# Layer 1's attention in eight tasks of 256 queries instead of four of 512

**Profile.** One profiled execution on the slowest core, in us unless ns is written; L12 is line 12 of the kernel. 1 busy time (PEld: TensorE's weight loads), 2 busy tenths in 40 slices (PEclk: granted clock), 3 DMA queues, 4 the chain that ended last, 5 costly groups with the idle time before them and its releaser, 6 DMA issues.

```text
span 413.5 us, 6595 instructions; the slowest of 8 cores (407.1 to 413.5 us)
## 1 busy us (share of the span) xinstructions
PE 344.6 (83%) x2661; PEld 195.7 (47%) x2661; DVE 250.2 (60%) x431; ACT 163.4 (40%) x218; POOL 78.1 (19%) x150
## 2 busy tenths in 40 slices
PE   0699957999899899989979999993977499999934
PEld 0345534444334343436757775582453245544623
DVE  1746697888889983162326723433359578884374
ACT  1153412556656569761101132200420247679022
POOL 4638260041101023230130200001000000000074
PEclk9999986999999999998989999996896699999958
DMA  6243000010001502009564300000020000000001
GB/s 185 59 97 103 2 3 2 4 31 15 18 2 39 158 15 57 15 10 256 119 181 137 114 0 2 0 2 0 0 52 0 2 2 3 3 2 3 2 1 51
DMA packets 14908, 18.07 MB, mean 44 GB/s; under 512 B 4269, under 2 KB 10221, under 8 KB 14878
## 3 DMA queue, kind: packets, MB, share of 16 engines
q1 hardware_dynamic: 13214, 15.48, 13.6%
q0 software_dynamic: 1664, 2.17, 2.1%
HBM read 15.22 MB, written 0.66 MB: 38 GB/s over the span
## 4 chain that ended last, share of the span: by engine, by line
PE 65%; DVE 13%; ACT 8%; DMA 5%; issue 5%; POOL 3%; SPq 1%; POOLq 0%; DVEq 0%; ACTq 0%
PE psum L1052 11%; DVE tops L1096 8%; PE psum L1455 8%; PE psum L855 8%; PE psum L1039 7%; PE psum L995 6%; ACT prob L1073 6%; PE psum L1018 5%; PE psum L872 4%; PE psum L1473 4%; PE psum L900 4%; PE psum L1258 3%; DMA x<-in_x 2%; DMA inverses<-den 2%; POOL rstd L476 2%
## 5 line engine op out<-in xcount | busy, mean ns | idle before, releaser
L1096 DVE TENSOR_REDUCE tops<-psum 128x2 f32<-128x1024 f32 (+3 forms) x120 | 132.9, 1150 | 23.6 <-PE psum L1018 23.2
L1073 ACT ACTIVATE prob<-psum 128x1024 f32<-128x1024 f32 (+3 forms) x128 | 110.3, 893 | 92.4 <-PE psum L1039 91.3
L1052 PE MATMUL psum<-prob,val 128*32 128x512 f32 (+7 forms) x640 | 61.8, 466 | 0.9 <-ACT prob L1073 0.9
L1018 PE MATMUL psum<-kT,qT 64*128 64x512 f32 (+3 forms) x288 | 59.9, 441 | 2.8 <-DVE tops L1096 1.7
L1039 PE MATMUL psum<-qT,kT 64*128 64x512 f32 (+7 forms) x320 | 57.1, 396 | 2.4 <-DVE tops L1096 1.5
L475 POOL TENSOR_SCALAR shifted<-moments 128x1 f32<-128x1 f32 (+2 forms) x23 | 5.3, 230 | 189.7 <-DVE moments L462 189.2
L995 PE MATMUL psum<-later_keys,eyes 64*128 64x256 bf16 (+2 forms) x288 | 29.1, 282 | 10.3 <-DVE tops L1096 4.8
L995 PE MATMUL psum<-earlier_queries,eyes 64*128 64x128 bf16 (+2 forms) x384 | 27.9, 225 | 10.0 <-DMA qT<-topT 6.8
L1018 PEld LDWEIGHTS psum<-kT,qT 64*128 64x128 f32 x288 | 28.7, 205 | 15.4 <-ACT prob L1073 6.1
L1358 ACT ACTIVATE prob<-psum 128x256 f32<-128x256 f32 x22 | 8.5, 384 | 66.7 <-PE psum L1455 66.7
L855 PE MATMUL psum<-normT,w_qkv 128*128 128x512 f32 (+1 forms) x64 | 32.3, 642 | 2.3 <-ACT normT L795 2.3
(11 more groups left out here) (115 smaller groups left out, 416.9 us busy)
## 6 DMA issues: line engine op xcount, KB each, us to landing
prob<-in_w_in SPq DMA_DIRECT2D x14, 256.0 KB, 3.4
prob<-in_w_down SPq DMA_DIRECT2D x14, 128.0 KB, 3.9
w_qkv<-in_w_qkv SPq DMA_DIRECT2D x2, 768.0 KB, 7.8
w_qkv<-in_w_in SPq DMA_DIRECT2D x6, 256.0 KB, 4.7
x<-in_x SPq DMA_DIRECT2D x2, 512.0 KB, 6.7
norm<-heads POOLq DMA_DIRECT2D x32, 32.0 KB, 1.8
scratch<-in_w_down SPq DMA_DIRECT2D x8, 128.0 KB, 4.8
normT<-inverses POOLq DMA_DIRECT2D x4, 256.0 KB, 5.1
```

The lines of the kernel that those rows point to most:

```text
L1018: last = nc.tensor.matmul(psum[:, slot_bank(s) + half, (a - a0) * keys:(a - a0 + 1) * keys], qT[halves[half], g, qc, a, j * P:(j + 1) * P] ...
L1052: last = nc.tensor.matmul(accs[h * VW:(h + 1) * VW, k % 2, q0 - qc * C:C], val[:, g, kb, h * VW:(h + 1) * VW], prob[:, v % PROBS, h // 2, ...
L1073: nc.scalar.activation(prob[:, v % PROBS, a0:a0 + per, :, 0:q1 - q0].rearrange("p a h q -> p h a q"), psum[:, slot_bank(s):slot_bank(s) + ...
L1096: nc.vector.reduce_max(tops[:, k, 0 if masked else 1, :, a0:a0 + per, j], psum[:, slot_bank(s):slot_bank(s) + 2, 0:per * keys] .rearrange( ...
```

**Timings so far.**

| | before |
|---|---|
| time, median of 3 runs (us) | 414.59 (414.47 to 414.71) |
| profiled execution's own time (us) | 415.3 |
| its span, slowest core (core 1) | 413.5 |
| spans of the 8 cores | 407.1 to 413.5 |
| TensorE busy in the span | 344.6 (83%) |
| VectorE busy | 250.2 (60%) |
| ScalarE busy | 163.4 (40%) |
| layer 1's maxima, scores and values (us from the span's start) | about 307 to 382 |

**Task.**

```python
scores = jnp.einsum('bqhd,bkhd->bhqk', q, k) * scale
bias = slopes[:, None, None] * rel[None, :, :]
scores = jnp.where(causal[None, None], scores + bias[None], jnp.finfo(scores.dtype).min)
attn = jax.nn.softmax(scores, axis=-1)
out = jnp.einsum('bhqk,bkhd->bqhd', attn, v).reshape(B, S, H)
return out @ w_proj + b_proj
```

**Patch.** Layer 1's tasks become a head group with two of its four query tiles. The first task of a group has queries 0 to 255 and sees 4 blocks of keys, the second has queries 256 to 511 and sees 8. Both add their values side by side in one bank of sums, which is read once a group as before. The rows of maxima of a task are 16, not 32, in four stores, not two. In `plan`, four weights of layer 1 are other numbers. Layer 0 keeps its tasks.

```diff
-EARLY_MAXIMA, EARLY_SCORES, SCORES_WEIGHT, VALUES_AT = (1.2, 0.58), (1.2, 0.31), (0.62, 1.1), (0.54, -0.07)
+EARLY_MAXIMA, EARLY_SCORES, SCORES_WEIGHT, VALUES_AT = (1.2, 1.2), (1.2, 1.77), (0.62, 0.43), (0.54, 0.13)
...
+Task = namedtuple("Task", "g qc first end")
+
+def groups_of(layer):
+    return [(g, qc) for qc in range(query_columns(layer) // C) for g in range(NG)]
+
 def tasks_of(layer):
-    return [(g, qc) for qc in range(query_columns(layer) // C) for g in range(NG)]
-
-def blocks_of(layer, qc):
-    if layer:
-        return [(kb, kb * OWN, C, OWN) for kb in range(TB)]
-    return [(kb, max(kb * P, qc * C), (qc + 1) * C, P if kb * P >= qc * C else 0) for kb in range(CT * (qc + 1))]
+    tiles = CT // (1 + layer)
+    return [Task(g, qc, first, first + tiles) for g, qc in groups_of(layer) for first in range(0, CT, tiles)]
+
+def blocks_of(layer, task):
+    step, diagonal = (OWN, OWN) if layer else (P, P)
+    q0, q1 = (task.qc * CT + task.first) * P, (task.qc * CT + task.end) * P
+    return [(kb, max(kb * step, q0), q1, diagonal if kb * step >= q0 else 0) for kb in range(q1 // step)]
...
+def top_pieces(task):
+    rows = MAX_PARTS * GH * (task.end - task.first)
+    pieces = 2 if task.end - task.first == CT else 2 * PAIRS
+    return rows, pieces, rows // pieces
...
-                for half in range(2):
-                    at = ROWS * half + MAX_ROW
-                    sp.dma_start(qT[at:at + MAX_PARTS, g, qc],
-                                 topT[half * TOP_ROWS // 2:(half + 1) * TOP_ROWS // 2, k % 2, :])\
-                        .then_inc(top_arrived[k % 2], 16)
+                for piece in range(pieces):
+                    at = ROWS * (2 * piece // pieces) + MAX_ROW
+                    pairs = slice(0, PAIRS) if pieces == 2 else slice(piece % PAIRS, piece % PAIRS + 1)
+                    sp.dma_start(qT[at:at + MAX_PARTS, g, qc, pairs, first * P:end * P],
+                                 topT[piece * size:(piece + 1) * size, k % 2, :]).then_inc(top_arrived[k % 2], 16)
...
                 for h in range(GH):
-                    last = nc.tensor.matmul(accs[h * VW:(h + 1) * VW, k % 2, q0 - qc * C:C],
+                    last = nc.tensor.matmul(accs[h * VW:(h + 1) * VW, m % 2, q0 - qc * C:q1 - qc * C],
                                             val[:, g, kb, h * VW:(h + 1) * VW], prob[:, v % PROBS, h // 2, h % 2, 0:q1 - q0],
-                                            start=b == 0, stop=b == len(blocks_of(layer, qc)) - 1, skip_group_check=True)
+                                            start=b == 0, stop=b == len(blocks_of(layer, task)) - 1, skip_group_check=True)
```

More of the change, by code:

```diff
@@ L98, in query_columns, with score_units @@
     return S if layer == 0 else S // SHARERS
+Task = namedtuple("Task", "g qc first end")
+def groups_of(layer):
+    return [(g, qc) for qc in range(query_columns(layer) // C) for g in range(NG)]
 def tasks_of(layer):
-    return [(g, qc) for qc in range(query_columns(layer) // C) for g in range(NG)]
-def blocks_of(layer, qc):
-    if layer:
-        return [(kb, kb * OWN, C, OWN) for kb in range(TB)]
-    return [(kb, max(kb * P, qc * C), (qc + 1) * C, P if kb * P >= qc * C else 0) for kb in range(CT * (qc + 1))]
+    tiles = CT // (1 + layer)
[4 more added lines that the diff above has]
+    return [(kb, max(kb * step, q0), q1, diagonal if kb * step >= q0 else 0) for kb in range(q1 // step)]
 def pairs_together(columns):
     return PAIRS if 2 * columns <= C else 1
-def score_units(layer, qc):
+def score_units(layer, task):
     units = []
-    for n, (_, q0, q1, _) in enumerate(blocks_of(layer, qc)):
+    for n, (_, q0, q1, _) in enumerate(blocks_of(layer, task)):
         per = pairs_together(q1 - q0)
@@ L124, in score_units, with maximum_units @@
     return units
-def maximum_units(layer, qc):
+def maximum_units(layer, task):
     units = []
-    for j in range(CT):
-        end = (CT * qc + j + 1) * P if layer == 0 else (j + 1) * SHARERS * P
+    for j in range(task.first, task.end):
+        end = (CT * task.qc + j + 1) * P if layer == 0 else (j + 1) * SHARERS * P
         for k0 in range(0, end, C):
@@ L136, in maximum_units, with unmasked_tiles @@
     return units
-def unmasked_tiles(layer, qc):
-    return sorted({j for masked, _, _, j, _, _ in maximum_units(layer, qc) if not masked})
+def unmasked_tiles(layer, task):
+    return sorted({j for masked, _, _, j, _, _ in maximum_units(layer, task) if not masked})
+def top_pieces(task):
+    rows = MAX_PARTS * GH * (task.end - task.first)
+    pieces = 2 if task.end - task.first == CT else 2 * PAIRS
+    return rows, pieces, rows // pieces
 def masked_keys(layer):
@@ L156, in __init__ @@
     def __init__(self, layer):
-        self.layer, self.tasks = layer, tasks_of(layer)
+        self.layer, self.tasks, groups = layer, tasks_of(layer), groups_of(layer)
+        self.sums_of = [groups.index((task.g, task.qc)) for task in self.tasks]
         self.pe = self.act = self.dve = 0.0
@@ L176, in maximum @@
     def maximum(self, s):
-        masked, _, per, _, _, keys = maximum_units(self.layer, self.tasks[s[1]][1])[s[2]]
+        masked, _, per, _, _, keys = maximum_units(self.layer, self.tasks[s[1]])[s[2]]
         return self.pairs_cost(per, keys, masked * masked_keys(self.layer)), 2 * per * keys / 0.96e3 + 0.165
     def score(self, s):
-        unit = score_units(self.layer, self.tasks[s[1]][1])[s[2]][s[3]]
-        _, q0, q1, diagonal = blocks_of(self.layer, self.tasks[s[1]][1])[unit[0]]
+        unit = score_units(self.layer, self.tasks[s[1]])[s[2]][s[3]]
+        _, q0, q1, diagonal = blocks_of(self.layer, self.tasks[s[1]])[unit[0]]
         return self.pairs_cost(unit[2], q1 - q0, diagonal), 2 * unit[2] * (q1 - q0) * 0.84e-3 + 0.17
@@ L196, in values_start @@
     def values_start(self, b):
-        before = self.left.get(b[0] - 2, 0.0 if b[0] < 2 else NEVER) if b[1] == 0 else 0.0
+        m = self.sums_of[b[0]]
+        before = self.left.get(m - 2, 0.0 if m < 2 else NEVER) if b[1] == 0 else 0.0
         return max(self.pe, self.ready[b] + BACK, before + BACK)
@@ L231, in step @@
         elif s[0] == "V":
-            _, q0, q1, _ = blocks_of(self.layer, self.tasks[k][1])[s[2]]
+            _, q0, q1, _ = blocks_of(self.layer, self.tasks[k])[s[2]]
             start = self.values_start(s[1:])
@@ L235, in step @@
             self.from_values = True
-            self.used[s[1:]] = self.sums[k] = self.pe + 0.2
+            self.used[s[1:]] = self.sums[self.sums_of[k]] = self.pe + 0.2
         elif s[0] == "P":
@@ L260, in plan @@
     maxima, scores, values, turns, outs = [], [], [], [], []
-    for k, (g, qc) in enumerate(tasks):
-        maxima += [("M", k, i) for i in range(len(maximum_units(layer, qc)))] + [("F", k)]
-        scores += [("E", k, n, i) for n, units in enumerate(score_units(layer, qc)) for i in range(len(units))]
+    for k, task in enumerate(tasks):
+        maxima += [("M", k, i) for i in range(len(maximum_units(layer, task)))] + [("F", k)]
+        scores += [("E", k, n, i) for n, units in enumerate(score_units(layer, task)) for i in range(len(units))]
     while maxima or scores or values or turns or outs:
@@ L288, in plan @@
         c.step(s)
-        qc = tasks[s[1]][1]
-        if s[0] == "E" and s[3] == len(score_units(layer, qc)[s[2]]) - 1:
+        task = tasks[s[1]]
+        if s[0] == "E" and s[3] == len(score_units(layer, task)[s[2]]) - 1:
             values.append(("V", *s[1:3]))
@@ L293, in plan @@
                 c.step(p)
-        if s[0] == "V" and s[2] == len(blocks_of(layer, qc)) - 1:
-            outs.append(("O", s[1]))
+        if s[0] == "V" and s[2] == len(blocks_of(layer, task)) - 1 and task.end == CT:
+            outs.append(("O", c.sums_of[s[1]]))
             if layer == 1 and s[1] == len(tasks) - 1:
@@ L346, in sandwich @@
             prob=sb("prob", [P, PROBS, PAIRS, 2, C]),
-            tops=sb("tops", [P, most, 2, 2, PAIRS, CT]),
-            rest=sb("rest", [P, most, 2, PAIRS * CT]),
+            tops=sb("tops", [P, most, 2, GH * CT]),
+            rest=sb("rest", [P, most, GH * CT]),
             topp=sb("topp", [P, most, TOP_ROWS]),
@@ L930, in attend @@
     accs = psum[:, 6:8, :]
-    tasks = tasks_of(layer)
+    tasks, groups = tasks_of(layer), groups_of(layer)
+    sums_of = [groups.index((task.g, task.qc)) for task in tasks]
     steps, slot_of, before = plan(layer)
@@ L940, in attend @@
                                             for name in ("top_arrived", "sums_arrived", "dens_left"))
-    heads_at = [k % 2 if layer == 0 else k for k in range(len(tasks))]
+    heads_at = [m % 2 if layer == 0 else m for m in range(len(groups))]
+    pieces = top_pieces(tasks[0])[1]
     ring_no, unit_no, block_no = {}, {}, {}
@@ L953, in attend @@
                 block_no[s[1:3]] = len(block_no)
-    block_end = {k: sum(len(blocks_of(layer, tasks[i][1])) for i in range(k + 1)) for k in range(len(tasks))}
```

(80 more changed lines are left out.)

**Estimate beforehand.** TensorE was taken as the limit once layer 1's scores flow. Start gain, split blocks, block starts and transposes summed as -7 + 2.0 + 1.6 + 1.1 = -2.3 us, perhaps -1 more at the end: 411.3 us, range 408.3 to 415.2.

**Outcome.** Change in run time: +3.0%.

| | before | after |
|---|---|---|
| median (us) | 414.53 (412.19 to 414.71, 4 runs) | 428.73 (424.30 to 450.37, 4 runs) |
| ratio to before, 95% interval | | 1.0303 (1.0263 to 1.0344) |
| span of the slowest core in the profiled execution | 413.5 (core 1) | 426.6 (core 0) |
| spans of the 8 cores | 407.1 to 413.5 | 416.5 to 426.6 |
| TensorE busy | 344.6 | 355.4 |

The change makes the kernel 3.0% slower, where 411.3 us and "faster" were forecast. In one of the four executions of the changed kernel (450.4 us), one of the four with the old weights (449.3) and one of the ten with the plan's number mended (426.2) the cores of a die ran slower at a lower clock; medians hold these, ratios and profiles do not.

A forecast was written before the change was run, and what follows sets the result against it.

The forecast's parts named there:

- The start of the scores: Layer 1's attention start: three maximum units needed first, not ten, so scores start near 319 us instead of 326.53.
- The rest of the maxima must still be done: Layer 1's remaining maxima stay on TensorE at about 0.5 us a unit; 7 of 9 us at the start regained.
- What the four stores cost: Before layer 1's first scores: three more stores of rows ahead, about 0.5 us off the 8.0 us gained.
- Later tasks' rows would arrive unseen: Layer 1's tasks after the first: the sum charged TensorE no wait for their rows of maxima.
- the way to the other side: Layer 1's tasks: VectorE and rows' DMA become the last wait, 1.5 us a group, 417 us; slower had chance 0.17.
- The clock: Layer 1's start only: granted clock 0.50 counted within 9 us of idle and lost clock, 7 taken back.
- TensorE's extra work: Layer 1 on TensorE: split blocks of values 2.0 us, four more block starts a group 1.6, more transposes 1.1.
- VectorE: Layer 1's head groups: this engine gets about 0.8 us more in each group's 14.5 and stays below TensorE.
- The end of the stage, perhaps 1 us shorter: Layer 1's last task after the last maxima: eight blocks of 256 queries or fewer, perhaps -1 us more.

**Why the prediction was wrong.**

The kernel went from 414.5 to 428.7 us, where 411.3 was forecast with a chance of 0.72 for faster and of 0.17 for slower. The main cause: in the order that the kernel's plan makes, the first scores of a head group's second task stand too soon behind the transpose of its maxima. The plan takes the rows of maxima to be there 2.0 us after their cast (the copy out of PSUM that follows the transpose); the scores can start only 3.7 to 3.85 us after it. TensorE waits 1.1 to 2.4 us for them in each of the four groups, the maxima behind them in its order come later too, and its granted clock is then at 0.50 for several microseconds (behind the last wait on all eight cores, behind the others on some). With the rows stored where nobody reads them and no scores waiting for them, so that the maxima are not subtracted, and the same instructions in the same order, the kernel took 411.6 us. With the plan's 2.0 us set to 3.9 it took 413.6. In what follows the stage is layer 1's attention, from the first product for the maxima to the start of the last exponential: it took 78.2 us on a core before and takes 88.5 on six cores now, 85.9 on one and 92.4 on the slowest.

- **The start of the scores: right.** They were forecast near 319 us, 7.5 us sooner, and came at 318.41 on a core whose stage starts 1.0 us earlier: 12.1 us behind the stage's first product, not 19.2, so 7.1 us sooner. Three units of maxima instead of ten bring the first exponential 7.0 us nearer to the stage's first product (13.1 us for 20.1).
- **The rest of the maxima must still be done: right.** The 7 us were not all gain. With the waits taken away the stage took 74.3 us for 78.2, so 3.9 us are what is left, with more narrow work and less half clock in the sum, and without the 4.8 us for which the kernel before waited too. For this reason its 411.6 us do not confirm the 411.3 of the forecast, which kept the first task's wait; the mended plan, which keeps it, gave 413.6.
- **What the four stores cost: too small.** I counted 0.5 us for three more stores ahead of the first scores; there are two more, four instead of two. Each further store is issued some 0.65 us after the last, and from the cast's end to the scores it took 3.85 us, not 2.77: 1.1 us at the first task, not 0.5, and nearly as much (3.70 us) at the later ones, where I counted nothing.
- **Later tasks' rows would arrive unseen: wrong, and this step turned the sign.** The sum took the start's gain and priced only TensorE's work after it. In the trace of before TensorE waits for rows once only (4.75 us, at the first task), but the plan of before had a task of 12 score units to lay over the rows of the next. Now a group's second task has only the first's four units ahead of it, and with rows expected after 2.0 us the plan puts too few of these and of other steps behind the transpose. That the wait can come back at every task I had named as the way to the other side, with 1.5 us a group and 417 us. The waits were of that size (1.3, 1.1, 1.1 and 2.4 us on the slowest core), but their consequence was not in it, and the kernel took 428.7 us.
- **The clock: left out of every task but the first.** The trace of before showed a granted clock of 0.50 after the one long wait, and I did not carry it to new waits. On six cores the stage has 23.9 us at half clock for 17.1, on the slowest 34.1. Each costs about 0.38 us, by cores with the same instructions and the same waits for rows (8.1 to 8.4 us), which puts the slowest core 3.9 us behind those six. The Trainium skill, "TensorE: Matmul & The Clock Gate", section "HAM oscillation — how this bites in real kernels", describes such falls in another kernel: bursts shorter than the wait for the next DMA, so that each burst starts at half clock. This trace agrees only in that the clock is at 0.50 behind waits for a DMA, for 350 to 356 us on core 0. Its bursts are not short: between the later waits TensorE works 16 to 19 us, and the waits are 1.1 to 2.4.
- **TensorE's extra work: about right in sum.** 2.0 us for split blocks of values, 1.6 for their starts and 1.1 for transposes make 4.7; the parts were not measured one by one. A block of 192 queries took the forecast 0.46 us. With the waits taken away TensorE was busy 67.4 to 67.7 us of the stage for 67.1 to 67.4 before, 0.2 more, with 6.8 us at half clock for 17.1. Busy time of cores of the changed kernel with 34.1 and 23.9 us at half clock differs by 4.2 us, 0.41 a microsecond, so the extra work is 0.2 + 10.3 x 0.41 = 4.4 us, an estimate.
- **VectorE: right.** It was to get 0.8 us more in each group and stay below TensorE; its busy time went from 250.2 to 253.7 us, 0.9 a group. Its longer idle time in the stage (15.8 us for 11.2 on core 1) is time in which it waits for TensorE.
- **The end of the stage, perhaps 1 us shorter: not in the changed kernel.** From the last parts of the maxima to the last exponential it was 385.5 - 368.9 = 16.6 us before and is 389.9 - 372.6 = 17.3 now, with a wait of 2.4 us in it. With the plan's number mended it was 381.7 - 366.6 = 15.1.
- **The new weights** of the plan were not in the sum, and with the old ones in the changed kernel it took 426.3 us: not the cause.

What stays open: the kernel with the plan's number mended is 0.36% faster than before (0.04% to 0.67%), too little to be counted as faster at a limit of 2%. Whether weights chosen for the measured 3.9 us would bring more was not tried. How the loss divides is an estimate from rows, as no run held the clock still: of the 10.3 us that the stage lost on six cores, 3.6 are waits for rows (8.4 less 4.8), 2.6 the clock (6.8 us more at 0.38 each), and the other 4.1 are near the extra work of 4.4, which the forecast had in its sum. Nor do waits add up one for one in another order: with the old weights in the changed kernel a core waited 10.5 us for rows with the same 23.9 us at half clock, and its stage took 88.0 us, not more than 88.5.

**What to carry to other kernels.**

Where an engine's order is fixed ahead, a transfer's latency is a distance in that order: before tasks are made smaller, check that the work between a transfer and its first use still takes longer than the transfer, issues of all its pieces included, and measure that time rather than keep the model's. A wait of a microsecond or two on TensorE is not priced by its length alone; add the stretch at half clock that can follow. To find the culprit among many parts of a change, let the transfer go to a place that nobody reads: the same instructions in the same order show what the wait was worth.

**What the hardware showed that I had not expected.**

The same wait lowers the clock on one core and not on another. In the changed kernel, core 0 waits 1.09 us ahead of 347.63 and runs at 0.50 from 350 to 356. Core 1 has the like wait, in its timeline and its windows:

```profile
343.04 0.50 PE L1062 MATMUL psum<-qT,kT 64*128 64x256 f32 x4 [1.12 <-DMA qT<-topT]
```

```profile
344.00:346.00 2.00, 1.79 (x22) 0.93 (x20) 1.84 (x2) 1.52 (x2) 0.00 (x0) 1.00 0.00 0
346.00:348.00 2.00, 2.00 (x30) 1.27 (x32) 0.87 (x3) 1.04 (x2) 0.00 (x0) 1.00 0.03 9
348.00:350.00 2.00, 1.90 (x30) 1.03 (x30) 1.40 (x2) 1.97 (x3) 0.00 (x0) 1.00 0.01 3
```

It stays at 1.00. Why one core falls and the other does not is not shown. The eight cores do the same work there, and their stages are 85.9 to 92.4 us long where they were alike to 0.3 us before. Since the time is that of the slowest core, such waits cost more than they do on a typical one. And a store of 2 KB holds SyncE's queue for 0.61 us, so that three of them take 2 us (364.08 to 366.05) before the fourth even starts.
